# The first layer's Wq, Wk and Wv kept by whole rows instead of by column halves

**Profile.** How to read it: one execution, slowest core, us unless ns; L and a number is a source line. 1 busy time by engine, 2 the same in 40 slices (tenths; PEclk the granted TensorE clock), 3 DMA queues, 4 the chain that set the end, 5 groups by cost and what they waited for, 6 DMA issues and landing times.

```text
span 298.2 us, 6501 instructions; the slowest of 8 cores (297.0 to 298.2 us)
## 1 busy us (share of the span) xinstructions
PE 289.0 (97%) x2464; PEld 265.1 (89%) x2464; DVE 181.3 (61%) x442; ACT 205.3 (69%) x572; POOL 206.4 (69%) x120
## 2 busy tenths in 40 slices
PE   6899999999999999999999999999999999999996
PEld 6888889888899998989999888799988888889995
DVE  4665753778636444166544978676556587867434
ACT  2498785578866965856663478978786679893531
POOL 2197699467993998698886046999598945699000
PEclk9999999999999999999999999999999999999999
DMA  6999329940466387556446110277642560000001
GB/s 158 212 271 262 108 77 303 221 127 0 128 176 194 101 191 245 174 154 195 147 143 162 51 42 31 71 195 213 160 138 75 143 196 15 2 3 0 2 0 37
DMA packets 28319, 38.21 MB, mean 128 GB/s; under 512 B 2560, under 2 KB 17920, under 8 KB 28160
## 3 DMA queue, kind: packets, MB, share of 16 engines
q1 hardware_dynamic: 28144, 37.77, 45.7%
q10 hardware_dynamic: 144, 0.02, 0.0%
HBM read 37.52 MB, written 0.26 MB: 127 GB/s over the span
## 4 chain that ended last, share of the span: by engine, by line
PE 74%; POOL 9%; DVE 7%; ACT 4%; DMA 3%; issue 1%; SPq 1%; ACTq 0%; DVEq 0%
PE psG L1129 11%; PE psG L1130 10%; PE psG L1131 10%; POOL WL L526 7%; PE psTM L1129 5%; PE psS L1280 4%; PE psTM L1130 4%; PE psTM L1131 4%; PE psS L1263 4%; DMA raw<-in_L_xattn_a_Wk 3%; PE psTM L1263 3%; PE psS L1295 2%; POOL Pr L533 2%; PE psS L1414 2%; PE psTM L1295 2%; ACT Pr L619 2%
## 5 line engine op out<-in xcount | busy, mean ns | idle before, releaser
L526 POOL TENSOR_TENSOR WL<-raw,WH 128x1024 fp32r<-128x1024 f32 x65 | 154.2, 2399 | 41.0 <-ACT WH L594 41.0
L594 ACT ACTIVATE WH<-raw 128x1024 fp32r<-128x1024 f32 x66 | 68.8, 1075 | 1.7 <-DMA raw<-in_L_xattn_a_Wv 1.7
L1129 PE MATMUL psG<-hTh,WH 128*128 128x256 f32 x192 | 56.6, 295 | 0.4 <-DVE cS L884 0.4
L533 POOL TENSOR_TENSOR Pr<-Pr,rsum 128x512 f32<-128x512 f32 x39 | 41.6, 1068 | 21.9 <-DVE rsum L916 21.6
L1130 PE MATMUL psG<-hTl,WH 128*128 128x256 f32 x192 | 54.2, 282 | 0.0
L1131 PE MATMUL psG<-hTh,WL 128*128 128x256 f32 x192 | 54.2, 282 | 0.0
L619 ACT ACTIVATE Pr<-psS,negmax 128x128 f32<-128x128 f32 x116 | 41.2, 394 | 7.4 <-DVE negmax L900 7.3
L932 DVE TENSOR_SCALAR QK<-psG 128x512 f32<-128x512 f32 (+1 forms) x48 | 26.6, 557 | 24.8 <-PE psG L1131 22.9
L1129 PE MATMUL psTM<-WH,OH 128*128 128x256 f32 x130 | 39.1, 301 | 0.0
L1129 PEld LDWEIGHTS psG<-hTh,WH 128*128 128x128 f32 x192 | 36.5, 190 | 2.7 <-issue 0.7
L1130 PE MATMUL psTM<-WL,OH 128*128 128x256 f32 x130 | 36.7, 282 | 0.0
(11 more groups left out here) (143 smaller groups left out, 639.7 us busy)
## 6 DMA issues: line engine op xcount, KB each, us to landing
raw<-in_L_xattn_Wq SPq DMA_DIRECT2D x10, 512.0 KB, 4.9
raw<-in_L_xattn_Wo SPq DMA_DIRECT2D x10, 512.0 KB, 3.9
raw<-in_L_xattn_a_Wo SPq DMA_DIRECT2D x4, 512.0 KB, 10.5
raw<-in_L_xattn_Wk SPq DMA_DIRECT2D x8, 256.0 KB, 4.4
raw<-in_L_xattn_Wk SPq DMA_DIRECT2D x16, 128.0 KB, 4.9
raw<-in_L_xattn_ff_Wp SPq DMA_DIRECT2D x8, 256.0 KB, 3.9
raw<-in_L_xattn_Wv SPq DMA_DIRECT2D x8, 256.0 KB, 3.6
raw<-in_L_xattn_Wv SPq DMA_DIRECT2D x16, 128.0 KB, 4.1
```

What stands on the lines that cost most here:

```text
L526: pool.tensor_tensor(WL[:, i % SLOTS, part], raw[:, i % RAWS, part], WH[:, i % SLOTS, part].bitcast(F32), ALU.subtract).then_inc(lo_done[" ...
L533: pool.tensor_tensor(p4, p4, rsum[:, s % RING, :].unsqueeze(2).to_broadcast([P, 4, P]), ALU.mult).then_inc(p_ready, 1)
L594: act.activation(WH[:, i % SLOTS, :], raw[:, i % RAWS, :], ACT.Copy).then_inc(hi_done, 1)
L1129: pe.matmul(ps, lh, rh, start=start, stop=False, skip_group_check=True)
```

**Timings so far.**

| what | us |
|---|---|
| time, median of 3 runs | 300.65 (300.13 to 301.12) |
| the profiled execution's own time | 299.98 |
| its span on the slowest core (core 0); all cores | 298.2; 297.0 to 298.2 |
| TensorE busy (97% of the span) | 289.0 |
| VectorE, ScalarE, GpSimd busy | 181.3, 205.3, 206.4 |
| low part of a whole unit on GpSimd, mean of 65 | 2.399 |
| rounding of a whole unit on ScalarE, mean of 66 | 1.075 |
| TensorE's granted clock, all slices | full speed |

**Computes.**

```python
h = layernorm(x, ln1_g, ln1_b)            # x: 16 x 128 x 256
q = (h @ a1_Wq).reshape(b, n, 16, 64)     # Wq, Wk, Wv: 256 x 1024
k = (h @ a1_Wk).reshape(b, n, 16, 64)
v = (h @ a1_Wv).reshape(b, n, 16, 64)
attn = softmax(einsum('bihd,bjhd->bhij', q, k) * 64 ** -0.5)
x = einsum('bhij,bjhd->bihd', attn, v).reshape(b, n, 1024) @ a1_Wo + a1_bo + x
# then cross attention and a gated MLP; a masked cross attention; a cross attention;
# and self attention, cross attention and a gated MLP once more
```

**Change tried.** In the first layer a unit of Wq, Wk or Wv becomes 128 whole rows of 1024 columns, loaded by one transfer of 4 KB rows; two units (rows 0 to 127 and 128 to 255) make up each matrix. The order of these units is now Q0, Q1, K0, K1, V0, V1, O0, O1. Of Q0, Q1, K0 and K1 both column halves (512 columns) are rounded and subtracted separately: ScalarE rounds all four first halves before any second half (the last two of them behind the rounding of x), GpSimd makes six of the eight low halves, VectorE two. V0 and V1 are rounded whole, between second halves. TensorE sums over the two units where it summed over two column blocks of one, so each pair needs both units of Q and both of K, and the values need both units of V. GpSimd now makes all whole low parts; VectorE made one of them (K1) before.

```diff
--- before.py
+++ after.py
@@ -80,7 +80,10 @@
 
 EARLY_K, EARLY_V = {0: 1, 1: 3, 3: 4, 4: 6}, {0: 1, 2: 3, 3: 4, 5: 6}
 
-HALVED = 2
+BY_ROWS = (0,)
+ROW_ORDER = ("Q0", "Q1", "K0", "K1", "V0", "V1", "O0", "O1")
+COLUMN_ORDER = ("Q0", "K0", "V0", "Q1", "K1", "O0", "V1", "O1")
+HALVED = 4
 WARM = 16
 SLOTS = 8
 RAWS = 6
@@ -93,7 +96,7 @@
 def units():
     for ph, kind in enumerate(KIND):
         if kind == SELF:
-            yield from [(ph, w, n) for w, n in ("Q0", "K0", "V0", "Q1", "K1", "O0", "V1", "O1")]
+            yield from [(ph, w, n) for w, n in (ROW_ORDER if ph in BY_ROWS else COLUMN_ORDER)]
         elif kind == CROSS:
             yield from [(ph, w, n) for w, n in ("Q0", "Q1", "O0", "O1")]
         elif kind == FF:
@@ -213,6 +216,8 @@
     if kind in (SELF, CROSS):
         first, last = {"Q": (3 * n, 4 * n + 2), "K": (3 * n, 4 * n + 2), "V": (4 * n, 4 * n + 3),
                        "O": (2 * n + 7, 2 * n + 9)}[w]
+        if ph in BY_ROWS and w != "O":
+            first, last = {"Q": (0, 3), "K": (0, 3), "V": (0, 5)}[w]
     elif kind == L1:
         first, last = {"Q": (n // 2, n // 2), "O": (n + 3, n + 3)}[w]
     else:
@@ -230,7 +235,7 @@
 
 def split_steps():
 
-    at = [-3, -2, -1, 0, 0, 1, 2, 3]
+    at = [-9, -9, -9, -9, -8, -8, 1, 3]
     for i in range(SLOTS, len(UNITS)):
         free = last_step(UNITS[i - SLOTS]) + 1
         spread = at[-1] + 1 if at.count(at[-1]) >= (2 if KIND[phase_of(at[-1])] == L1 else 1) else at[-1]
@@ -269,7 +274,7 @@
 def pool_cols(i):
 
     step = SPLIT_STEP[i]
-    return 0 if i < HALVED or i == 4 else UNIT
+    return UNIT
 
 
 POOL_COLS = [pool_cols(i) for i in range(len(UNITS))]
@@ -277,7 +282,7 @@
 
 
 def has_low(e, i):
-    return LO_COLS[e][i].stop > LO_COLS[e][i].start
+    return i >= HALVED and LO_COLS[e][i].stop > LO_COLS[e][i].start
 
 
 def low_count(e, i):
@@ -294,6 +299,8 @@
         return "out_done", outs_before(ph, per * (n + 1))
     if w in "KV" and kind != SELF:
         return "g_full", USE_AT[("F" + w, ph, 2 * n + 1)] + 1
+    if ph in BY_ROWS:
+        return "g_full", USE_AT[("V", ph, 1, 1) if w == "V" else ("QK", ph, PAIRS - 1)] + 1
     if w in "QK":
         return "g_full", USE_AT[("Q", ph, n, 1) if kind == L1 else ("QK", ph, 4 * n + 3)] + 1
     if w == "V":
@@ -355,8 +362,8 @@
         raw_loaded = [sem(f"raw_loaded{i}") for i in range(RAWS)]
         hi_done = sem("hi_done")
         lo_done = {e: sem(f"lo_done_{e}") for e in ("pool", "dve")}
-        half_loaded = [sem(f"half_loaded{i}") for i in range(HALVED)]
-        half_hi, half_lo = sem("half_hi"), sem("half_lo")
+        half_hi = [sem(f"half_hi{h}") for h in range(2)]
+        half_lo = [[sem(f"half_lo{i}_{h}") for h in range(2)] for i in range(HALVED)]
         ident_ready = sem("ident_ready")
         ln_step, z_ready, merged = sem("ln_step"), sem("z_ready"), sem("merged")
         four_eps_ready, moments_ready, root_ready = sem("four_eps_ready"), sem("moments_ready"), sem("root_ready")
@@ -395,14 +402,15 @@
 
         def split_done(i):
             whole = [(lo_done[e], low_count(e, i)) for e in LO_COLS if has_low(e, i)]
-            return whole + [(half_lo, i + 1)] if i < HALVED else whole
+            return [(half_lo[i][h], 1) for h in range(2)] if i < HALVED else whole
 
         def half(of, i, h):
 
-            return of.rearrange("p (c h n) -> p c h n", c=2, h=2)[:, :, h, :]
+            return of[:, i, h * 512:(h + 1) * 512]
 
         def rounded(i):
-            return hi_done, i + 1
+            assert i >= HALVED
+            return hi_done, i + 1 - HALVED
 
         score_tiles = [psS[0], psS[1], psTM, psS[0], psTM, psTM, psS[0], psS[0]]
         score_at = [0, 0, 0, 0, 0, GT, 0, GT]
@@ -455,6 +463,8 @@
             src = t[names["UD".index(w) if KIND[ph] == FF else "QKVO".index(w)]]
             if w in "OD":
                 return [(to.rearrange("p (c n) -> p c n", c=4), src.rearrange("(c p) n -> p c n", p=P)[:, 4 * n:4 * n + 4, :])]
+            if ph in BY_ROWS:
+                return [(to, src[n * P:(n + 1) * P, :])]
             if w == "U":
                 halves_of = src.rearrange("(c p) (s n) -> p c s n", p=P, s=2)
                 return [(to[:, c * 512:(c + 1) * 512].rearrange("p (s n) -> p s n", s=2),
@@ -493,16 +503,12 @@
                         mask_loaded, 16)
 
             sp.dma_start(X[:, :, :], t["x"].rearrange("b p n -> p b n")).then_inc(x_loaded, 16)
-            for h in range(2):
-                for i in range(HALVED):
-                    src = t[WEIGHTS[0][i]].rearrange("(c p) n -> p c n", p=P)[:, :, h * GT:(h + 1) * GT]
-                    sp.dma_start(half(raw[:, i, :], i, h), src).then_inc(raw_loaded[i] if h else half_loaded[i], 16)
             for i in range(len(UNITS)):
                 if i >= RAWS:
 
                     for done, due in split_done(i - RAWS):
                         sp.wait_ge(done, due)
-                for to, src in loads(i) if i >= HALVED else ():
+                for to, src in loads(i):
                     sp.dma_start(to, src).then_inc(raw_loaded[i % RAWS], 16)
                 others(i)
             for b in range(B):
@@ -544,10 +550,17 @@
                 pool.tensor_tensor(XB[:, :, :], X[:, :, :], rows[:, ph:ph + 1, :].to_broadcast([P, B, D]),
                                    ALU.add).then_inc(xb_ready, 1)
 
-            for i in range(HALVED):
-                pool.wait_ge(half_hi, i + 1)
-                pool.tensor_tensor(half(WL[:, i, :], i, 0), half(raw[:, i, :], i, 0), half(WH[:, i, :], i, 0).bitcast(F32),
-                                   ALU.subtract).then_inc(half_lo, 1)
+            def low_half(i, h):
+                pool.wait_ge(half_hi[h], i + 1)
+                pool.tensor_tensor(half(WL, i, h), half(raw, i, h), half(WH, i, h).bitcast(F32),
+                                   ALU.subtract).then_inc(half_lo[i][h], 1)
+
+            for i in range(3):
+                low_half(i, 0)
+            low_half(0, 1)
+            low_parts(-8)
+            low_half(2, 1)
+            low_half(3, 1)
 
             def attention(ph):
                 for d in range(DOUBLES + 1):
@@ -698,11 +711,7 @@
                         round_context()
                     if d < 4:
                         exps(ph, 2 * d)
-                        if ph == 0 and d == 0:
-                            round_unit(UNIT_AT[(0, "Q", 1)])
                         exps(ph, 2 * d + 1)
-                        if ph == 0 and d == 0:
-                            round_unit(UNIT_AT[(0, "K", 1)])
                     if d == 4:
                         if KIND[ph + 1] == FF and ph + 1 not in BY_TABLE:
                             load_table(ACT.Gelu)
@@ -756,17 +765,24 @@
                 layer_end(ph, splits_at(STEP_BASE[ph] + 7))
                 round_units(STEP_BASE[ph] + 8)
 
-            for i in range(HALVED):
-                act.wait_ge(half_loaded[i], 16)
-                act.activation(half(WH[:, i, :], i, 0), half(raw[:, i, :], i, 0), ACT.Copy).then_inc(half_hi, 1)
+            def round_half(i, h):
+                act.wait_ge(raw_loaded[i], raw_due(i))
+                act.activation(half(WH, i, h), half(raw, i, h), ACT.Copy).then_inc(half_hi[h], 1)
+
+            for i in range(2):
+                round_half(i, 0)
             act.wait_ge(ident_ready, 2)
             act.wait_ge(four_eps_ready, 1)
             act.wait_ge(norms_loaded, 16)
             split_x(0)
-            for i in range(HALVED):
-                act.wait_ge(raw_loaded[i], raw_due(i))
-                act.activation(half(WH[:, i, :], i, 1), half(raw[:, i, :], i, 1), ACT.Copy).then_inc(hi_done, 1)
-            round_units(-1)
+            for i in range(2, 4):
+                round_half(i, 0)
+            for i in range(2):
+                round_half(i, 1)
+            round_unit(UNIT_AT[(0, "V", 0)])
+            for i in range(2, 4):
+                round_half(i, 1)
+            round_unit(UNIT_AT[(0, "V", 1)])
             for ph, kind in enumerate(KIND):
                 if kind == FF:
                     act.wait_ge(hidden_bias_loaded, 16)
@@ -1106,10 +1122,10 @@
             norm(0, lambda b: dve.wait_ge(x_loaded, 16))
             dve.wait_ge(norms_loaded, 16)
             split_x(0)
-            for i in range(HALVED):
-                dve.wait_ge(*rounded(i))
-                dve.tensor_tensor(half(WL[:, i, :], i, 1), half(raw[:, i, :], i, 1), half(WH[:, i, :], i, 1).bitcast(F32),
-                                  ALU.subtract).then_inc(lo_done["dve"], 1)
+            for i, h in ((3, 0), (1, 1)):
+                dve.wait_ge(half_hi[h], i + 1)
+                dve.tensor_tensor(half(WL, i, h), half(raw, i, h), half(WH, i, h).bitcast(F32),
+                                  ALU.subtract).then_inc(half_lo[i][h], 1)
             for ph, kind in enumerate(KIND):
                 if kind == L1:
                     dve.wait_ge(mask_loaded, 16)
@@ -1139,20 +1155,23 @@
                     pe.wait_ge(*drained(n - 2))
```

(42 more changed lines are left out.)

**Outcome.** New time over old: 1.0110, so slower.

The changed kernel takes 303.91 us (median, 303.59 to 305.96), 300.88 us before on the same chip: a ratio of 1.0110, 95% interval 1.0076 to 1.0145. It is slower by about 3 us. The medians count every run and the ratios leave out those in a slower state of the chip, as one before at 325.44 us; without it the median before is 300.65 us.

The account below looks back on a forecast made before the run. TensorE was taken to stream from about 10 us, so only what precedes the first scores counts: one 0.7 us hole exchanged for another, less about 0.2 us, giving 300.4 us, range 299.0 to 302.8.

Parts of the forecast that it names:

- What set the time: TensorE streams almost without a break from about 10 us, so only what happens ahead of its first scores changes the time.
- the arrival of K's second unit: Loads ahead of the first pair: X and four 512 KB blocks in by about 10.5 us at core 3's 300 GB/s.
- The exchange of holes: TensorE ahead of the first scores: one 0.7 us hole exchanged for another, less about 0.2 us.
- The rival named in the prediction: Core 0 stays near 150 GB/s from 4.5 to 12.5 us, scores begin about 17.4 us, 304 us; slower given 0.27.
- The hope in rows of 4 KB: Loads at the start: 4 KB rows may lift core 0's slump to some 150 GB/s and even out the cores.
- V: Low parts of V on GpSimd, 2.40 us each, end at about 17.9 us, just when the values want them.

**Why the prediction was wrong.**

The main cause: in the row layout TensorE can't finish its first pair of heads before four units (2.1 MB) behind X have landed, where two pieces of 0.26 MB were enough. Q0, Q1, K0 and K1 land in the order of their issue, on the slowest core at about 6.7, 8.5, 12.1 and 13.3 us; the first scores start at 15.56 to 18.17 us instead of 12.30 to 13.87 us, and the rest of the kernel takes no longer than before. One kernel run with rows kept and Q, K and V all queued by first column halves measured 1.0032 of the time before (1.0000 to 1.0065); the same kernel with whole rows queued unit by unit measured 1.0107 (1.0063 to 1.0151), and the changed kernel 1.0110.

- **What set the time** was seen rightly: only what lies ahead of the first scores counts. From a fixed point behind them to the end of the span the cores take 267.1 to 267.3 us, and took 267.5 to 267.7 us before.
- **The step that failed** is the arrival of K's second unit. The prediction took X and four units, 2.36 MB, at 300 GB/s, had them in by about 10.5 us and the scores within 0.2 us of before. K1 was there only at 11.8 to 13.3 us, for two reasons. The bytes were slower: 2.36 MB had moved by 11.0 to 12.0 us, core by core, as each core averaged 172 to 205 GB/s over the first 9 us, where core 3 had 224 GB/s before; core 3, whose earlier rate had been taken, had moved 2.02 MB by 10.5 us instead of 2.38. And bytes moved are not a transfer landed: K1 came 0.4 to 2.3 us behind that point, as far as slices of 0.5 us tell. Core 6, the slowest, had moved 2.4 MB by 11.0 us and got K0 only at 12.05 and K1 at 13.3 us; by 13.0 us it had moved 2.97 MB, 0.6 MB more than the queue up to K1 holds, so part of it belonged to transfers queued behind. The same lag stood in the trace before: cores 0, 4 and 7 had moved 1.31 MB by 9.5 us, as much as X and all four pieces of Q0 and K0 hold, but the last of them landed at 11.83, 11.28 and 10.85 us. With that lag alone K1 was due at about 12 to 13 us, and the forecast would have been slower.

Bytes moved on cores 6 and 3 of the changed kernel, GB/s in slices of 0.5 us from 0 to 20 us:

```profile
GB/s 0 0 0 49 142 359 359 328 41 16 254 205 352 336 270 385 352 238 229 360 213 311 295 213 295 328 295 275 274 198 166 104 70 60 23 59 207 285 238 178
...
GB/s 0 0 0 1 46 304 270 2 16 279 213 319 205 295 352 295 254 385 303 213 287 295 295 336 418 336 336 295 264 344 268 130 18 0 2 37 152 190 322 334
```

The Trainium skill's page "DMA: Bandwidth & Descriptors", in "Why a DMA increments its semaphore by 16 and not by 1", says that one transfer runs on up to 16 engines that finish independently, and that only the full count means that all has landed. The trace agrees with that as far as it goes: K1's landing is 0.4 to 2.3 us behind its bytes. The same page, in "Queues, rings and completion order", says that each engine takes its descriptors in ring order, but that transfers need not complete in the order of issue. On the slowest core Q0, Q1, K0 and K1 landed in the order of issue.

The Trainium skill's page "HBM Reference", in "Specifications (TRN2)", gives about 358 GB/s for a core whose neighbour streams too; an estimate by it is 6.6 us for 2.36 MB. The measured landing of K1, 11.8 to 13.3 us after the span's start, decides.

- **The exchange of holes** therefore failed in size: a hole of 0.7 us behind K was to take the place of one of 0.7 us ahead of the scores. Before the change the largest such hole was 0.90 us, on core 4, and 0.68 us on core 0. Now the wait for K's first unit was 2.76 us on the slowest core and 0.68 to 1.18 us on six others, each with 0.22 to 0.84 us more for the second unit. GpSimd's low part of Q1 came late as well, with waits of 0.39 to 1.26 us on six cores, which the prediction didn't have.
- **The clock was missing from the sum.** On the slowest core TensorE stood 2.76 us, and behind that the granted clock was 0.66 from 14 to 19 us: partly 1.2 GHz, with matmuls 0.21 us apart instead of 0.12. From the first matmul with K's second unit to the first scores it took 3.44 us (14.73 to 18.17) where core 0, in full clock, took 2.31 us (13.92 to 16.23), so about 1.1 us of this core's 4.9 us is the clock. The Trainium skill's page "TensorE: Matmul & The Clock Gate", in "Part 1: The HAM clock gate", says that idleness of the engine throttles it to half; the trace agrees. In each of the four executions the slowest core was one with a mean clock of 0.989 to 0.994. But the clock is the smaller part: over these executions the spans of cores that kept theirs are 300.3 us on average, where such cores took 297.7 us before, and the spans of those that lost it 301.6 us, part of which is their longer wait. Filler matmuls in the waits kept the clock on 58 of 64 spans instead of 12 of 32, and the time became 303.31 us, ratio 1.0080 (1.0044 to 1.0115), an interval that overlaps the changed kernel's.
- **The rival named in the prediction**, core 0 keeping a slump to 150 GB/s, its fourth block landing near 13.9 us and 304 us, came about in outcome (303.91 us), but not by its mechanism: core 0 got that block at 12.5 us, and it was not one core that kept a slump, all eight were late. That the number agrees is luck.
- **The hope in rows of 4 KB** found nothing: the same order in rows of 2 KB measured 1.0138 (1.0093 to 1.0184), an interval that overlaps that of the 4 KB rows, and with 4 KB rows every core had a slump near 4 us.
- **V** was forecast just in time. In the changed kernel that held on all cores but one (0.3 us), since K came late. Once only the first halves of Q and K were brought forward, the values waited up to 3.3 us in two pieces for V, the exponentials queued behind V's rounding on ScalarE, and the kernel took 305.76 us, ratio 1.0152: bringing forward one operand alone moved the hole.

What stays open is the last 0.3% of the rows kept with halves in order of use. Its first scores lie 0.6 to 3.8 us behind those of before, core by core, and a core in full clock takes 298.4 us instead of 297.7 us. Its trace points at more than bytes: on seven of eight cores ScalarE came to the first halves of K0 and K1 without a wait for a transfer, and TensorE then waited 0.44 to 0.58 us for GpSimd's low half of K0 (1.27 us), so four pieces to work off ahead of the first pair, where there were two, may cost something of their own. No run separates that from the transfers.

**What to carry to other kernels.**

At a start like this one that waits for weights, count for each first use the bytes queued ahead of it and not those it reads: splitting a matrix by the contraction dimension makes the first output wait for all of it, splitting by output columns only for its share. Take the arrival of a transfer from landings in the trace, not from the bytes moved; here they differ by 0.4 to 2.3 us. And where one operand's queue is shortened, look at the next one in the same queue and at the in-order engine that will stand at it.

**What was not expected of the hardware.**

In the changed kernel every core moved next to nothing in one or two slices of 0.5 us between 3.5 and 5 us, 0 to 57 GB/s (on core 6 41 and 16 GB/s from 4 to 5 us); in the kernel before four of eight cores had such a dip. No run here shows what causes it.

Waits of a similar size did not end alike for the clock: in the changed kernel core 0, with holes of 0.39, 1.18 and 0.84 us, kept a granted clock of 1.00 from 9 to 19 us, and core 5, with 1.26, 0.98 and 0.29 us, was at 0.71 from 14 to 19 us. Core 4 had no such hole but stood 2.12 us, up to 8.10 us, for the normalised x, and was at 0.74 from 9 to 14 us.
